# A gated fusion with layer norm: VectorE's order in a stage, the width of the bracket product, the covariance chain and the place of the constants' load

## The chip, the cores and the metric

The kernel runs on one core of one Trainium2 chip. The metric is the device time of one execution in microseconds (us). The engines are TensorE (PE in the profile, with PEld for its weight loads), VectorE (DVE), ScalarE (ACT), GpSimd (POOL) and SyncE (SP, which only issues transfers here).

## The reference

`x` has 8 batch elements of 512 tokens with 256 features, `cond` 8 rows of 256.

```
keep = cond < 0.8                           # a feature is forced where a row keeps none
x    = x + keep[:, None, :] * x             # so x times a gain of 1 or 2 per feature
attn = (cond @ Wv.T + bv) @ Wo.T + bo
h1   = gelu([x, attn] @ Wg1.T + bg1)        # 512 features into 256
g    = sigmoid(h1 @ Wg2.T + bg2)            # one number per token
f    = g * attn + (1 - g) * x
out  = x + (f - mean(f)) * rsqrt(var(f) + 1e-5) * gamma + beta
```

## The kernel before, in words

Everything that depends on the batch element alone is made in a **head**: the gains, `attn` (called `a` in the code), its centred form `a_cent`, the bias row of the gate (`bias_parts`, L746 and L563), and rows for the final sum (`row_parts`, `ln_rhs`). The head's weights and constants come by a list of transfers that SP issues at L279 to L287, one behind the other: wv, wo, the constants `consts` (a 128x128 identity, a permutation, and a few narrow columns), the first `xt`, the attn half of the gate's weights (`wg_a`), the x half (`wg_x`), wg2, the second `xt`, the first `x`. A small pack of columns, `cols`, comes by ScalarE's queue (L390).

The mean of `a` is a TensorE product with a matrix of ones (L740). VectorE turns it into the covariance columns at L554 to L557: minus the mean, `a_cent`, then two writes of -2 `a_cent` into side columns of `wg_x`. TensorE's first gate waits for the first of these writes (`cov_ready`, L778).

Then the kernel goes through **stages** s = 0 to 9, one batch element entering per stage, in an order written out by hand on each engine (`step` functions; TensorE at L851 to L891, VectorE at L649 to L694, ScalarE at L459 to L490). A batch element's 512 tokens are four tiles of 128; two tiles are a pair. Its work spans three stages:

- gate(i), L799 and L806: the gate's product for tile i, with the side columns that give means and covariances. ScalarE copies the side columns (L429) and applies gelu (L430); VectorE's logit(i), L580, multiplies with wg2 and sums.
- turn_back(j), L822: four transposes per pair of tiles that bring x back with tokens in the rows, into a pair bank of PSUM (`e_pair`). ScalarE squares it (L436). A pair bank is used again two batch elements on, so turn_back(j) of stage s waits until both combines of that pair of element s-2 are done (L814).
- tanh (L443), then VectorE's variance (L627 to L638), then GpSimd's power -1/2 (L364), the rows of the final product (`lhs`, L366) and the scale `pt` (L370). Behind them GpSimd multiplies the next x by its gains in one large product (L346).
- rows_turn, rows_high, rows_split (L832, L448, L615) turn these rows into weights `lhsT`; bracket(j), L840, adds two products of 256 columns into the pair bank; VectorE's combine(i), L609, adds the scaled x, and SP stores the result once all four combines are done (L318).

The next element's transposed x is scaled by its gains on two engines: block 0 by ScalarE (whole_k0, L400), block 1 by VectorE (whole_k1, L589). gate(0) of the next stage waits for both, and SP waits for both before it loads a later xt into the same slot.

VectorE's order in a stage s = 2 to 6 is: logit(3) of the element before, rows_split, variance, logit(0), whole_k1, combine(0), combine(1), logit(1), combine(2), combine(3), logit(2). TensorE's is: gate(0), bracket(0), bracket(1), gate(1), gate(2), turn_back(0), gate(3), rows_turn, turn_back(1). ScalarE's is: square(2), tanh, square(3), tile(0), tile(1), whole_k0, tile(2), square(0), square(1), tile(3), rows_high. Engines wait for each other by semaphores; each engine's own order is fixed.

Of the kernel before, what the change touches and what calls it, by code (L numbers as in the profile page):

```python
# [26 lines left out]
BATCH, TOKENS, D = 8, 512, 256  # L27
P = 128
KB = D // P
TILES = TOKENS // P  # L30
# [9 lines left out]
SIDE = 3  # L40
W_AT = SIDE + 1
W_END = W_AT + D
GATE_COLS = W_END + 1 + BATCH - SIDE
# [9 lines left out]
C_INDEX = C_DIM + KB  # L53
COL_PACK = C_INDEX + BATCH
K_IDENT, K_LANE = 0, P
K_NEGLO = K_LANE + BATCH
K_PERM = K_NEGLO + 1
K_TILE = K_PERM + P
K_PACK = K_TILE + TILES

# [3 lines left out]
def shape_constants():  # L64

    k = np.zeros((P, K_PACK), np.float32)
    k[:, K_IDENT:K_IDENT + P] = np.eye(P)
    for half in (0, LO):
        for b in range(BATCH):
            k[half + b, K_LANE + b] = 1.0  # L70
    perm = k[:, K_PERM:K_TILE]
    for i in range(TILES):
        mu, beta = Q_ROWS + i * PARTS, MU_ROWS + i * BETA_PARTS
        for part, half in enumerate((0, LO, 0)):
            for b in range(BATCH):
                perm[half + A_ROW + b, (b * TILES + i) * PARTS + part] = SCALE
            perm[half + GAMMA_ROW, mu + part] = SCALE
        for part, half in enumerate((0, LO)):
            perm[half + BETA_ROW, beta + part] = 1.0
        for first in [(b * TILES + i) * PARTS for b in range(BATCH)] + [mu]:  # L80
            k[first:first + PARTS, K_TILE + i] = 1.0
            k[first + 2, K_NEGLO] = -1.0
        k[beta:beta + BETA_PARTS, K_TILE + i] = 1.0
    return k


def build(nc, x, xt, wv, wo, wgx, wga, cols, consts, bg1, wg2, out, rows_dram):
# [6 lines left out]
    with ExitStack() as ctx:  # L94
        def sb(name, shape, dt=f32):
            return ctx.enter_context(nc.sbuf_tensor(name, shape, dt))
# [14 lines left out]
        cond = cols_sb[:, C_COND:C_COND + KB * BATCH].rearrange("p (k b) -> p k b", k=KB)  # L111
        ones = sb("ones", [P, P])
        perm_r = sb("perm_r", [P, P], f32r)
        lane_r = sb("lane_r", [P, BATCH, P], f32r)
# [14 lines left out]
        a_lanes = sb("a_lanes", [P, KB, P])  # L129
        neg_mean_a = sb("neg_mean_a", [P, BATCH])  # L130
        a_cent = sb("a_cent", [P, KB, BATCH])
# [145 lines left out]
        def _(sp):  # L277

            sp.dma_start(wv_sb[:].rearrange("p k e -> p (k e)"), wv).then_inc(s_wv, 16)  # L279
            sp.dma_start(wo_sb[:].rearrange("p k e -> p (k e)"), wo).then_inc(s_wo, 16)  # L280
            sp.dma_start(consts_sb[:], consts).then_inc(s_consts, 16)
            sp.dma_start(xt_sb[:, 0], xt_v[0]).then_inc(xt_loaded[0], 16)
            sp.dma_start(wg_a[:].rearrange("p k e -> p (k e)"), wga).then_inc(s_wga, 16)
            sp.dma_start(wg_x[:, :, W_AT:W_END], wgx.rearrange("p (k e) -> p k e", k=KB)).then_inc(s_wgx, 16)
            sp.dma_start(wg2_sb[:], wg2.to_broadcast([P, D])).then_inc(s_wg2, 16)
            sp.dma_start(xt_sb[:, 1], xt_v[1]).then_inc(xt_loaded[1], 16)
# [38 lines left out]
        def _(pool):  # L325
            pool.memset(ones_b[:], 1.0).then_inc(cleared, 1)  # L326
            pool.memset(bg1_lanes[:], 0.0).then_inc(cleared, 1)
            pool.memset(ones[:], 1.0).then_inc(cleared, 1)
            pool.memset(v_lanes[:], 0.0).then_inc(cleared, 1)
# [3 lines left out]
            pool.memset(wg_x[:, :, W_END:W_END + 1], 1.0 / D).then_inc(cleared, 1)  # L333
            pool.memset(minus_half[:], -0.5).then_inc(cleared, 1)
            pool.memset(lhs[:], 0.0).then_inc(lhs_cleared, 1)
            pool.wait_ge(lhs_cleared, 1)
# [52 lines left out]
        def _(act):  # L389
# [5 lines left out]
            act.wait_ge(cleared, 3)  # L395
            nc.scalar.activation(junk_a[:, 0, 0, 0:1], ones[:, 0:1], ACT.Gelu).then_inc(table_loaded, 1)
# [15 lines left out]
            nc.scalar.activation(h_bank[1][:, 0:D], bg1_lanes[:], ACT.Copy).then_inc(bg1_ready, 1)  # L412
            act.wait_ge(s_consts, 16)
            nc.scalar.activation(lane_r[:], consts_sb[:, K_LANE:K_LANE + BATCH].unsqueeze(2).to_broadcast([P, BATCH, P]), ACT.Copy).then_inc(lane_ready, 1)
            nc.scalar.activation(perm_r[:], consts_sb[:, K_PERM:K_TILE], ACT.Copy).then_inc(perm_ready, 1)
            act.wait_ge(gain_ready, 1)
            whole_k0(0, 0)
            scaled(0, 1, xT[:, 0, 1]).then_inc(first_k1_ready, 1)
            act.wait_ge(half_ready, 1)

# [79 lines left out]
        def _(dve):  # L500
            links = [0]

            def link(ins):

                links[0] += 1
                ins.then_inc(dve_link, 1)
                dve.wait_ge(dve_link, links[0])
# [6 lines left out]
            link(nc.vector.tensor_scalar(gamma_scaled[:], cols_sb[:, C_GAMMA:C_GAMMA + KB], -SCALE, None, ALU.mult))  # L514
            link(nc.vector.tensor_copy(index_f[:], cols_sb[:, C_INDEX:COL_PACK].bitcast(i32)))
            link(nc.vector.tensor_scalar(wrap[:], index_f[:], 0.0, float(D), ALU.is_lt, ALU.mult))
# [3 lines left out]

            dve.wait_ge(cleared, 9)
            dve.wait_ge(v_ready, 1)
# [30 lines left out]
            dve.wait_ge(a_sum_ready, 1)  # L553
            link(nc.vector.tensor_scalar(neg_mean_a[:], e_bank[1][:, 0:BATCH], -1.0 / D, None, ALU.mult))  # L554
            link(nc.vector.tensor_tensor(a_cent[:], aT, neg_mean_a[:].unsqueeze(1).to_broadcast([P, KB, BATCH]), ALU.add))
            nc.vector.tensor_scalar(wg_x[:, :, 0:SIDE], a_cent[:, :, 0:SIDE], -2.0, None, ALU.mult).then_inc(cov_ready, 1)
            nc.vector.tensor_scalar(wg_x[:, :, W_END + 1:GATE_COLS], a_cent[:, :, SIDE:BATCH], -2.0, None, ALU.mult).then_inc(cov_ready, 1)  # L557
            nc.vector.tensor_tensor(lanes(row_lanes, A_ROW), both(a_cent[:]), per_partition(C_GAMMA), ALU.mult).then_inc(row_lanes_ready, 1)
# [16 lines left out]
            def step(s, u):  # L575
# [20 lines left out]
                def bracket_rows(i):  # L596

                    dve.wait_ge(ln_rhs_psum, 1)
                    nc.vector.tensor_scalar(ln_rhs[:, i], bracket_bank, consts_sb[:, K_TILE + i:K_TILE + i + 1], None, ALU.mult).then_inc(ln_rhs_ready, 1)

# [11 lines left out]
                def rows_split(b):  # L612

                    dve.wait_ge(lhs_hi_ready, b + 1)
                    nc.vector.scalar_tensor_tensor(lhsT[:], lhs_hi[:].bitcast(f32), consts_sb[:, K_NEGLO:K_NEGLO + 1], lhs_bank,  # L615
                                                   ALU.mult, ALU.add).then_inc(lhsT_ready, 1)
# [32 lines left out]
                if s <= LAST:  # L649
# [11 lines left out]
                    if first:  # L661
                        x_gains(0)
                    if s < LAST:
                        whole_k1()
                    if done:
                        combine(0)
                        combine(1)
                    if s == 1:
                        bracket_rows(2)
# [29 lines left out]
        def _(pe):  # L699
# [11 lines left out]
            def wide(ap):  # L711
                return ap.unsqueeze(1).to_broadcast([P, P // BATCH, BATCH])
# [26 lines left out]
            for k in range(KB):  # L739
                last = mm(e_bank[1][:, 0:P], ones[:], wide(a_lanes[:, k, 0:BATCH]), start=(k == 0), stop=(k == KB - 1))  # L740
            last.then_inc(a_sum_ready, 1)
# [7 lines left out]
            def rows_bundle():  # L749

                pe.wait_ge(row_lanes_ready, 3)
                for k in range(KB):
                    last = mm(e_bank[3][:, k * P:(k + 1) * P], row_lanes[:, k], ident, start=(k == 0), stop=(k == KB - 1), is_transpose=True)
                last.then_inc(rows_psum, 1)

            def a_square():

                pe.wait_ge(a_sq_ready, 1)
                for k in range(KB):
                    last = mm(e_bank[1][:, P:P + BATCH], ones[:], a_sq[:, k], start=(k == 0), stop=(k == KB - 1))  # L760
                last.then_inc(ss_a_psum, 1)
# [18 lines left out]
            def step(s, u):  # L780
# [53 lines left out]
                def bracket(j):  # L834

                    pe.wait_ge(lhsT_ready, s - 1)
                    if s == SLOTS:
                        pe.wait_ge(ln_rhs_ready, TILES)
                    for i in (2 * j, 2 * j + 1):
                        last = mm(e_pair(s - 2, u, j)[:, (i % 2) * D:(i % 2 + 1) * D], lhsT[:], ln_rhs[:, i],  # L840
                                  start=False, stop=True, skip_group_check=True)
                    last.then_inc(d_ready, 1)

# [90 lines left out]
```

## Time and profile before

| what | us |
|---|---|
| median of 3 runs | 66.51 (66.48 to 67.06) |
| profiled execution | 66.81 |
| its span | 64.9 |
| TensorE busy | 57.8 (89%) |
| VectorE busy | 44.4 (68%) |
| ScalarE busy | 41.9 (65%) |
| GpSimd busy | 38.0 (59%) |

The span runs from the first to the last recorded instruction of the profiled execution; the rest of its time lies around it. Busy shares are means over a head, stages and a tail with different limits. Matmuls overlap each other, and a matmul's listed time reaches from its start to its modelled end, so the distance between ends is what one costs in a row of them.

### The profile page before, as it was taken

Reading aid. Unit: us, or ns where it says so; the run is one execution under the profiler, and the core shown is the slowest. Engines: PE = TensorE matmul, PEld = TensorE weight load, DVE = VectorE, ACT = ScalarE, POOL = GpSimd, SP = SyncE. Lnnn points to the kernel's source line nnn. Section 1 sums busy time; section 2 is a strip of 40 time slices with the busy share of each in tenths; the row PEclk is TensorE's granted clock in tenths of the full one; section 3 lists DMA queues with packets and bytes.
Section 4 is the critical chain, followed back from the end, with each engine's and each line's share of the span. In section 5 each row is a group of like instructions: output and inputs, shape, how many; then the busy total and the mean of one; then the engine's idle time right before and its main releaser. Section 6 shows DMA issues by size and latency. Waiting matters only on the chain.

```text
span 64.9 us, 1353 instructions
## 1 busy us (share of the span) xinstructions
PE 57.8 (89%) x371; PEld 50.1 (77%) x371; DVE 44.4 (68%) x198; ACT 41.9 (65%) x161; POOL 38.0 (59%) x78
## 2 busy tenths in 40 slices
PE   3998969999999999998999999999999999966900
PEld 3977848999899977996998699699869979754600
DVE  0055247796896799489579957975995796688600
ACT  0737180779889857948894796879479728912220
POOL 6910000059379979559946974995698389565000
PEclk9999999999999999999999999999999999999999
DMA  0699889659978985799199558927003400703444
GB/s 0 232 251 333 293 324 419 265 124 389 434 194 313 358 265 199 288 303 361 71 326 376 230 227 283 389 86 323 0 0 154 174 5 18 305 10 138 186 154 169
DMA packets 5072, 14.56 MB, mean 224 GB/s; under 512 B 692, under 2 KB 1224, under 8 KB 5064
## 3 DMA queue, kind: packets, MB, share of 16 engines
q1 hardware_dynamic: 4744, 14.17, 59.3%
q10 hardware_dynamic: 320, 0.30, 1.3%
q8 instruction: 3, 0.05, 0.3%
q14 instruction: 5, 0.04, 0.2%
HBM read 10.26 MB, written 4.20 MB: 223 GB/s over the span
## 4 chain that ended last, share of the span: by engine, by line
PE 30%; ACT 23%; DVE 19%; issue 11%; DMA 9%; SPq 3%; DVEq 0%
ACT junk_a L436 15%; PE bank L799 14%; DMA wg_a<-in_wga 9%; DVE xg L609 9%; PE bank L822 7%; DVE xT L589 3%; ACT bank L430 2%; ACT lhs_hi L448 2%; PE bank L806 2%; PE bank L746 2%; PE bank L847 2%; DVE cv L636 2%; DVE cc L630 2%; PE bank L840 1%; DVE cd L634 1%
## 5 line engine op out<-in xcount | busy, mean ns | idle before, releaser
L799 PE MATMUL bank<-wg_x,xT 128*128 128x260 f32 (+2 forms) x128 | 33.1, 383 | 0.0
L346 POOL TENSOR_TENSOR xg<-x_sb,xg_gain 128x1024 f32<-128x1024 f32 x8 | 19.1, 2382 | 10.2 <-DVE xg_gain L594 10.2
L799 PEld LDWEIGHTS bank<-wg_x,xT 128*128 128x128 f32 x128 | 21.9, 190 | 2.5 <-DVE z L580 0.3
L580 DVE CUSTOM_DVE_ANT_0 junk_v<-bank,wg_sb 128x256 f32<-128x256 f32 x32 | 13.4, 420 | 5.1 <-ACT bank L430 4.9
L436 ACT ACTIVATE junk_a<-bank,stat 128x256 f32<-128x256 f32 x32 | 14.9, 469 | 2.1 <-PE bank L822 2.1
L806 PE MATMUL bank<-bias_parts,lane_r 128*128 128x256 f32 x32 | 15.0, 468 | 0.0
L609 DVE SCALAR_TENSOR_TENSOR xg<-xg,pt,bank 128x256 f32<-128x256 f32 x30 | 12.9, 476 | 0.6 <-PE bank L840 0.6
L430 ACT ACTIVATE bank<-bank 128x256 f32<-128x256 f32 x32 | 12.2, 381 | 0.0
L429 ACT ACTIVATE stat<-bank 128x4 f32<-128x4 f32 (+4 forms) x32 | 5.5, 173 | 9.2 <-PE bank L806 9.0
L364 POOL TENSOR_TENSOR rs<-ve,minus_half 128x4 f32<-128x4 f32 x8 | 8.3, 1039 | 4.1 <-DVE ve L638 4.1
L822 PE MATMUL bank<-consts_sb,xT 128*128 128x128 f32 x64 | 9.9, 277 | 0.8 <-DVE xg L609 0.5
L822 PEld LDWEIGHTS bank<-consts_sb,xT 128*128 128x128 f32 x64 | 7.3, 141 | 2.4 <-DVE xg L609 2.3
L400 ACT ACTIVATE xT<-xt_sb,gain 128x512 f32<-128x512 f32 x9 | 6.3, 709 | 1.5 <-DMA xt_sb<-in_xt 1.5
L705 PE MATMUL bank<-ones_b 128*128 128x128 bf16 x65 | 5.7, 254 | 1.5 <-POOL ones_b L326 1.0
L806 PEld LDWEIGHTS bank<-bias_parts,lane_r 128*128 128x128 f32 x32 | 6.1, 189 | 0.9
L436 ACT ACTIVATION_READ_ACCUMULATOR junk_a<-bank,stat 128x1 f32 x32 | 6.2, 195 | 0.0
L705 PEld LDWEIGHTS bank<-ones_b 128*128 128x128 bf16 x65 | 4.9, 116 | 1.7 <-POOL ones_b L326 1.0
L840 PE MATMUL bank<-ln_rhs,lhsT 128*128 128x256 f32 x32 | 5.7, 295 | 0.1
L840 PEld LDWEIGHTS bank<-ln_rhs,lhsT 128*128 128x128 f32 x32 | 4.5, 189 | 0.7 <-DVE lhsT L615 0.3
L355 POOL TENSOR_SCALAR tm<-th 128x4 f32<-128x4 f32 x8 | 1.8, 230 | 5.2 <-ACT th L443 5.2
L448 ACT ACTIVATE lhs_hi<-bank 128x128 fp32r<-128x128 f32 x8 | 2.2, 272 | 2.6 <-PE bank L832 2.6
L589 DVE TENSOR_SCALAR xT<-xt_sb,gain 128x512 f32<-128x512 f32 x7 | 3.4, 482 | 0.0
(90 smaller groups left out, 59.4 us busy)
## 6 DMA issues: line engine op xcount, KB each, us to landing
xt_sb<-in_xt SPq DMA_DIRECT2D x8, 512.0 KB, 5.6
x_sb<-in_x SPq DMA_DIRECT2D x8, 512.0 KB, 5.4
out<-xg SPq DMA_DIRECT2D x6, 512.0 KB, 2.8
out<-xg SPq DMA_DIRECT2D x3, 256.0 KB, 2.0
xg_gain<-late_gain_rows SPq DMA_DIRECT2D x1, 512.0 KB, 6.8
wv_sb<-in_wv SPq DMA_DIRECT2D x1, 256.0 KB, 3.0
wo_sb<-in_wo SPq DMA_DIRECT2D x1, 256.0 KB, 3.3
wg_a<-in_wga SPq DMA_DIRECT2D x1, 256.0 KB, 6.1
```

Of the source, the lines that this page charges most:

```text
L346: pool.tensor_tensor(xg[:, b, at], x_sb[:, x_slot(b), at], xg_gain[:, b:b + 1].to_broadcast([P, step_of, D]), ALU.mult).then_inc(xg_ready, 1)
L364: pool.tensor_tensor(rs[:], ve[:, u], minus_half[:], ALU.pow).then_inc(pool_step, 1)
L400: return nc.scalar.activation(to, xt_sb[:, x_slot(b), k], ACT.Copy, scale=gain[:, k, b:b + 1])
L430: nc.scalar.activation(h_bank[h_at(s * TILES + i)][:, W_AT:W_END], h_bank[h_at(s * TILES + i)][:, W_AT:W_END], ACT.Gelu).then_inc(gelu_don ...
L436: nc.scalar.activation(junk_a[:, u, i], e_pair(b, u, i // 2)[:, (i % 2) * D:(i % 2 + 1) * D], ACT.Square, bias=stat[:, u, i, mean_at(b):me ...
L580: nc.vector.tensor_tensor_reduce(junk_v[:, i], h_bank[h_at(s * TILES + i)][:, W_AT:W_END], wg2_sb[:], 1.0, 0.0, ALU.mult, ALU.add, accum_o ...
L609: nc.vector.scalar_tensor_tensor(at, at, pt[:, u, i:i + 1], e_pair(b, u, i // 2)[:, (i % 2) * D:(i % 2 + 1) * D], ALU.mult, ALU.add).then_ ...
L705: mm(bank[1][:, P:2 * P], ones_b[:], ones_b[:], start=True, stop=True)
L799: mm(h_bank[h_at(s * TILES + i)][:, cols], x1, w, start=(n == 0), stop=False)
L806: mm(h_bank[h_at(s * TILES + i)][:, W_AT:W_END], lane_r[:, s], bias_parts[:], start=False, stop=True).then_inc(h_ready, 1)
L822: last = mm(to, xT[:, u, k, tokens], ident, start=(at == 0), stop=(at == TOKENS - P), is_transpose=True)
L840: last = mm(e_pair(s - 2, u, j)[:, (i % 2) * D:(i % 2 + 1) * D], lhsT[:], ln_rhs[:, i], start=False, stop=True, skip_group_check=True)
```

## The change

VectorE's order in a stage changes: combine(0) and combine(1) now stand ahead of whole_k1. bracket(j) is one product of 512 columns in place of two of 256. The product with ones that gives the mean of `a` uses a matrix of 2/256, so that VectorE writes the covariance columns from it directly, in one step each, and makes `a_cent` behind them. The load of `consts` moves from the third place of SP's list to behind `wg_x`; what is left in it is the identity and the permutation, and the narrow columns move into `cols`. Waits follow: ScalarE makes `lane_r` from `cols`, and copies the permutation behind its first two scalings; TensorE waits for `consts` in rows_bundle; GpSimd fills the ones later, and a_square waits for that.

```diff
             sp.dma_start(wo_sb[:].rearrange("p k e -> p (k e)"), wo).then_inc(s_wo, 16)
-            sp.dma_start(consts_sb[:], consts).then_inc(s_consts, 16)
             sp.dma_start(xt_sb[:, 0], xt_v[0]).then_inc(xt_loaded[0], 16)
             sp.dma_start(wg_a[:].rearrange("p k e -> p (k e)"), wga).then_inc(s_wga, 16)
             sp.dma_start(wg_x[:, :, W_AT:W_END], wgx.rearrange("p (k e) -> p k e", k=KB)).then_inc(s_wgx, 16)
+            sp.dma_start(consts_sb[:], consts).then_inc(s_consts, 16)
...
-            pool.memset(ones[:], 1.0).then_inc(cleared, 1)
+            pool.memset(two_over_d[:], 2.0 / D).then_inc(cleared, 1)
...
             pool.memset(minus_half[:], -0.5).then_inc(cleared, 1)
+            pool.memset(ones[:], 1.0).then_inc(cleared, 1)
...
-            act.wait_ge(s_consts, 16)
-            nc.scalar.activation(lane_r[:], consts_sb[:, K_LANE:K_LANE + BATCH].unsqueeze(2).to_broadcast([P, BATCH, P]), ACT.Copy).then_inc(lane_ready, 1)
-            nc.scalar.activation(perm_r[:], consts_sb[:, K_PERM:K_TILE], ACT.Copy).then_inc(perm_ready, 1)
+            act.wait_ge(s_cols, 16)
+            nc.scalar.activation(lane_r[:], cols_sb[:, C_LANE:C_LANE + BATCH].unsqueeze(2).to_broadcast([P, BATCH, P]), ACT.Copy).then_inc(lane_ready, 1)
             act.wait_ge(gain_ready, 1)
             whole_k0(0, 0)
             scaled(0, 1, xT[:, 0, 1]).then_inc(first_k1_ready, 1)
+            act.wait_ge(s_consts, 16)
+            nc.scalar.activation(perm_r[:], consts_sb[:, K_PERM:K_PACK], ACT.Copy).then_inc(perm_ready, 1)
...
-            link(nc.vector.tensor_scalar(neg_mean_a[:], e_bank[1][:, 0:BATCH], -1.0 / D, None, ALU.mult))
-            link(nc.vector.tensor_tensor(a_cent[:], aT, neg_mean_a[:].unsqueeze(1).to_broadcast([P, KB, BATCH]), ALU.add))
-            nc.vector.tensor_scalar(wg_x[:, :, 0:SIDE], a_cent[:, :, 0:SIDE], -2.0, None, ALU.mult).then_inc(cov_ready, 1)
-            nc.vector.tensor_scalar(wg_x[:, :, W_END + 1:GATE_COLS], a_cent[:, :, SIDE:BATCH], -2.0, None, ALU.mult).then_inc(cov_ready, 1)
+            twice_mean = e_bank[1][:, 0:BATCH].unsqueeze(1).to_broadcast([P, KB, BATCH])
+            nc.vector.scalar_tensor_tensor(wg_x[:, :, 0:SIDE], aT[:, :, 0:SIDE], -2.0, twice_mean[:, :, 0:SIDE], ALU.mult, ALU.add).then_inc(cov_ready, 1)
+            nc.vector.scalar_tensor_tensor(wg_x[:, :, W_END + 1:GATE_COLS], aT[:, :, SIDE:BATCH], -2.0, twice_mean[:, :, SIDE:BATCH],
+                                           ALU.mult, ALU.add).then_inc(cov_ready, 1)
+            link(nc.vector.scalar_tensor_tensor(a_cent[:], twice_mean, -0.5, aT, ALU.mult, ALU.add))
...
-                    if s < LAST:
-                        whole_k1()
                     if done:
                         combine(0)
                         combine(1)
+                    if s < LAST:
+                        whole_k1()
...
-                last = mm(e_bank[1][:, 0:P], ones[:], wide(a_lanes[:, k, 0:BATCH]), start=(k == 0), stop=(k == KB - 1))
+                last = mm(e_bank[1][:, 0:P], two_over_d[:], wide(a_lanes[:, k, 0:BATCH]), start=(k == 0), stop=(k == KB - 1))
...
             def rows_bundle():
 
                 pe.wait_ge(row_lanes_ready, 3)
+                pe.wait_ge(s_consts, 16)
...
                 pe.wait_ge(a_sq_ready, 1)
+                pe.wait_ge(cleared, 10)
...
-                    for i in (2 * j, 2 * j + 1):
-                        last = mm(e_pair(s - 2, u, j)[:, (i % 2) * D:(i % 2 + 1) * D], lhsT[:], ln_rhs[:, i],
-                                  start=False, stop=True, skip_group_check=True)
-                    last.then_inc(d_ready, 1)
+                    mm(e_pair(s - 2, u, j)[:], lhsT[:], ln_rhs[:, 2 * j:2 * j + 2].rearrange("p i d -> p (i d)"),
+                       start=False, stop=True, skip_group_check=True).then_inc(d_ready, 1)
```

## Rows read from the trace of the kernel before

**Rows 1.** The page: the profiled execution's span.
```profile
span 64.9 us, 1353 instructions
```

**Rows 2.** Waits of the whole kernel: who waited for whom, us in total, times, longest.
```profile
PEld bank L822 <- DVE xg L609: 2.3, 5, 0.5
```

**Rows 3.** The chain that ended last, in one stage: start us, us, what.
```profile
24.58 0.67 PE bank L822 x4
...
29.14 0.40 DVE xT L589
29.54 0.79 DVE xg L609 x2
...
30.38 0.67 PE bank L822 x4
```

**Rows 4.** Timeline of the same stage: start us, us, engine line op out<-in [idle before <-releaser].
```profile
24.78 0.87 DVE L609 SCALAR_TENSOR_TENSOR xg<-xg,pt,bank 128x256 f32<-128x256 f32 x2
...
26.17 0.60 PE L822 MATMUL bank<-consts_sb,xT 128*128 128x128 f32 x4
...
26.80 0.47 ACT L436 ACTIVATE junk_a<-bank,stat 128x256 f32<-128x256 f32 x1
...
27.64 0.23 POOL L355 TENSOR_SCALAR tm<-th 128x4 f32<-128x4 f32 x1 [0.74 <-ACT th L443]
...
28.88 1.04 POOL L364 TENSOR_TENSOR rs<-ve,minus_half 128x4 f32<-128x4 f32 x1 [0.53 <-DVE ve L638]
...
29.06 0.48 DVE L589 TENSOR_SCALAR xT<-xt_sb,gain 128x512 f32<-128x512 f32 x1
...
29.73 0.47 PE L806 MATMUL bank<-bias_parts,lane_r 128*128 128x256 f32 x1
29.99 0.23 POOL L366 TENSOR_TENSOR lhs<-tq,rs 128x24 f32<-128x24 f32 x1
...
30.31 0.38 ACT L430 ACTIVATE bank<-bank 128x256 f32<-128x256 f32 x1
30.33 2.37 POOL L346 TENSOR_TENSOR xg<-x_sb,xg_gain 128x1024 f32<-128x1024 f32 x1
```

**Rows 5.** Timeline of the head and of stage 0.
```profile
1.64 0.42 SPq L281 DMA_DIRECT2D consts_sb<-in_consts  x1
...
3.07 0.62 SPq L284 DMA_DIRECT2D wg_x<-in_wgx  x1
...
7.53 0.71 PE L740 MATMUL bank<-a_lanes,ones 128*128 128x128 f32 x4
...
8.19 1.33 ACT L400 ACTIVATE xT<-xt_sb,gain 128x512 f32<-128x512 f32 x2 [1.51 <-DMA xt_sb<-in_xt]
...
8.76 0.17 DVE L556 TENSOR_SCALAR wg_x<-a_cent 128x6 f32<-128x6 f32 x1
...
8.76 1.13 PE L746 MATMUL bank<-wg_a,a_lanes 128*128 128x256 f32 x4 [0.52 <-DMA wg_a<-in_wga]
...
9.63 0.74 PEld L799 LDWEIGHTS bank<-wg_x,xT 128*128 128x128 f32 x4
...
10.40 0.36 PEld L753 LDWEIGHTS bank<-consts_sb,row_lanes 128*128 128x128 f32 x2
...
13.44 0.48 DVE L589 TENSOR_SCALAR xT<-xt_sb,gain 128x512 f32<-128x512 f32 x1
...
13.66 2.48 POOL L346 TENSOR_TENSOR xg<-x_sb,xg_gain 128x1024 f32<-128x1024 f32 x1 [10.19 <-DVE xg_gain L594]
```

**Rows 6.** The chain again, in stages 6 and 7, where these groups don't wait.
```profile
49.57 0.44 PE bank L822 x4
...
51.01 0.47 PE bank L840 x4
```

**Rows 7.** Transfers by issue: queue, KB each, us from issue to landing.
```profile
wg_x<-in_wgx SPq DMA_DIRECT2D x1, 256.0 KB, 6.3
...
consts_sb<-in_consts SPq DMA_DIRECT2D x1, 134.5 KB, 3.8
```

More of the change, by code:

```diff
@@ L53 @@
 C_INDEX = C_DIM + KB
[L54 to L59, printed above, removed]
+C_LANE = C_INDEX + BATCH
+C_NEGLO = C_LANE + BATCH
+C_TILE = C_NEGLO + 1
+COL_PACK = C_TILE + TILES
+K_IDENT, K_PERM, K_PACK = 0, P, 2 * P
 WARM_UP, FILL_V, FILL_A, WARM_UP_SQUARES, WARM_UP_POWER = 24, 3, 4, 14, 20
@@ L66, in shape_constants @@
     k = np.zeros((P, K_PACK), np.float32)
+    narrow = np.zeros((P, COL_PACK - C_LANE), np.float32)
+    lane, neg_low, tile_rows = narrow[:, 0:BATCH], narrow[:, C_NEGLO - C_LANE], narrow[:, C_TILE - C_LANE:]
     k[:, K_IDENT:K_IDENT + P] = np.eye(P)
@@ L69, in shape_constants @@
         for b in range(BATCH):
-            k[half + b, K_LANE + b] = 1.0
-    perm = k[:, K_PERM:K_TILE]
+            lane[half + b, b] = 1.0
+    perm = k[:, K_PERM:K_PACK]
     for i in range(TILES):
@@ L80, in shape_constants @@
         for first in [(b * TILES + i) * PARTS for b in range(BATCH)] + [mu]:
[L81 to L84, printed above, removed]
+            tile_rows[first:first + PARTS, i] = 1.0
+            neg_low[first + 2] = -1.0
+        tile_rows[beta:beta + BETA_PARTS, i] = 1.0
+    return k, narrow
 def build(nc, x, xt, wv, wo, wgx, wga, cols, consts, bg1, wg2, out, rows_dram):
@@ L112, in build @@
         ones = sb("ones", [P, P])
+        two_over_d = sb("two_over_d", [P, P])
         perm_r = sb("perm_r", [P, P], f32r)
@@ L129, in build @@
         a_lanes = sb("a_lanes", [P, KB, P])
-        neg_mean_a = sb("neg_mean_a", [P, BATCH])
         a_cent = sb("a_cent", [P, KB, BATCH])
@@ L395, in _ @@
             act.wait_ge(cleared, 3)
-            nc.scalar.activation(junk_a[:, 0, 0, 0:1], ones[:, 0:1], ACT.Gelu).then_inc(table_loaded, 1)
+            nc.scalar.activation(junk_a[:, 0, 0, 0:1], two_over_d[:, 0:1], ACT.Gelu).then_inc(table_loaded, 1)
             def scaled(b, k, to):
@@ L514, in _ @@
             link(nc.vector.tensor_scalar(gamma_scaled[:], cols_sb[:, C_GAMMA:C_GAMMA + KB], -SCALE, None, ALU.mult))
-            link(nc.vector.tensor_copy(index_f[:], cols_sb[:, C_INDEX:COL_PACK].bitcast(i32)))
+            link(nc.vector.tensor_copy(index_f[:], cols_sb[:, C_INDEX:C_LANE].bitcast(i32)))
             link(nc.vector.tensor_scalar(wrap[:], index_f[:], 0.0, float(D), ALU.is_lt, ALU.mult))
@@ L519, in _ @@
                                          cols_sb[:, C_DIM:C_DIM + KB].unsqueeze(2).to_broadcast([P, KB, BATCH]), ALU.is_equal))
-            dve.wait_ge(cleared, 9)
+            dve.wait_ge(cleared, 10)
             dve.wait_ge(v_ready, 1)
@@ L598, in bracket_rows @@
                     dve.wait_ge(ln_rhs_psum, 1)
-                    nc.vector.tensor_scalar(ln_rhs[:, i], bracket_bank, consts_sb[:, K_TILE + i:K_TILE + i + 1], None, ALU.mult).then_inc(ln_rhs_ready, 1)
+                    nc.vector.tensor_scalar(ln_rhs[:, i], bracket_bank, cols_sb[:, C_TILE + i:C_TILE + i + 1], None, ALU.mult).then_inc(ln_rhs_ready, 1)
                 def combine(i, b=s - 2, u=u):
@@ L614, in rows_split @@
                     dve.wait_ge(lhs_hi_ready, b + 1)
-                    nc.vector.scalar_tensor_tensor(lhsT[:], lhs_hi[:].bitcast(f32), consts_sb[:, K_NEGLO:K_NEGLO + 1], lhs_bank,
+                    nc.vector.scalar_tensor_tensor(lhsT[:], lhs_hi[:].bitcast(f32), cols_sb[:, C_NEGLO:C_NEGLO + 1], lhs_bank,
                                                    ALU.mult, ALU.add).then_inc(lhsT_ready, 1)
@@ L907, in rows @@
         return np.ascontiguousarray(np.asarray(a).T.reshape(KB, P, D).transpose(1, 0, 2).reshape(P, KB * D))
-    consts = shape_constants()
+    consts, narrow = shape_constants()
     dims = np.arange(D, dtype=np.float32).reshape(KB, P).T
@@ L920 @@
             [columns(cond_1024), np.broadcast_to(np.asarray(L1_cond_bg2).reshape(1, 1), (P, 1)), columns(L1_cond_bv),
-             columns(L1_cond_bo), columns(L1_cond_gamma), columns(L1_cond_beta), dims, index], axis=1)),
+             columns(L1_cond_bo), columns(L1_cond_gamma), columns(L1_cond_beta), dims, index, narrow], axis=1)),
         "consts": consts,
```

## The prediction

> **What bounds the kernel now.** I read the page first: a span of 64.9 us [rows 1]. The profiled execution took 66.81 us, so 1.9 us lie around the span; the median of the runs shown, 66.51 us, is 0.3 us below it. I sum against 66.81 and take the same difference off the median.
>
> Then the waits of the whole kernel, looking for a wait of TensorE. One line stands out: the weight loads of the transposes at L822 wait for VectorE's combine at L609, five times, 2.3 us in all [rows 2]. Five is the number of stages (s=2 to 6) in which both a combine and a scaling of block 1 run. Third came the chain of one such stage [rows 3]: transposes end at 24.58 + 0.67 = 25.25; ScalarE squares, VectorE makes the variance; then VectorE scales block 1 of the next batch element (L589, 0.40 on the chain), combines two tiles (0.79), and only then may the next transposes start at 30.38. The distance 30.38 - 24.58 = 5.80 us is the stage. The scaling at L589 stands in this loop though nothing in the loop reads what it writes: TensorE wants it in the next stage. That it also costs TensorE shows in the timeline [rows 4]: the last matmul of gate(2) ends at 29.73 + 0.47 = 30.20.
>
> Outside the loop I read the head's timeline [rows 5]. TensorE is through with the mean of `a` at 7.53 + 0.71 = 8.24, starts the bias product only at 8.76, and the row says for whom it sat: 0.52 us for the transfer of wg_a. ScalarE's first scaling waited 1.51 us for the first xt. Behind that product the chain runs on along TensorE, so what is gained there is gained for all that follows.
>
> **The change part by part.**
>
> 1. *Combine ahead of the scaling.* The 0.40 us between the starts of L589 and L609 leave the loop [rows 3, 4]: 5.80 - 0.40 = 5.40. What is late next? Call C the end of the second combine and X the end of the first transposes; today X is C + 0.71 (0.04 to notice and 0.67). Four paths have to fit.
> - TensorE itself: second transposes end at 26.17 + 0.60 = 26.77, which is X + 1.52; from there to the end of gate(2) at 30.20 are 3.43; four transposes that don't wait take 0.44 [rows 6]. Sum 1.52 + 3.43 + 0.44 = 5.39. So TensorE alone allows 5.39, and the loop 5.40: almost the same.
> - The scaling now stands before the logit and combines 2 and 3. Today the second pair starts at 24.78 and ends at 25.65 [rows 4], 1.12 after C (24.53); with 0.40 before it, C + 1.52. The second transposes wait for that, and with the same 0.71 they end at C + 2.23 = X + 1.52: exactly where they end today. No cover is left here.
> - ScalarE starts square(2) at 26.80 = X + 1.55, 0.03 behind the end of those transposes [rows 4].
> - ScalarE's gelu of tile 2 runs 30.31 to 30.69 [rows 4], and square(0) may start some 0.1 before it ends, since neighbours overlap by that much here; today it waits 0.4 beyond that, and it would start about when X allows.
> The scaled block itself is late by 0.8 us at most (two combines), ending near C + 0.40; gate(0) of the next stage reads it more than a microsecond after X. SP waits for it too before it loads xt, but in SP's queue that stands behind the wait for the output of the whole stage, so nothing moves. Sum: the first of the five stages gets 0.38 (TensorE's own order ends at 30.20 + 0.44 against 31.04 by the combine), four get up to 0.40, 1.98 in all. Since three paths stand within 0.03 us of the loop, I take 0.02 off each: **1.9 us**. Bounds: 2.0 above; below, 1.0, if each second transpose stalls with its weights not loaded ahead (a stalled group takes 0.67 and not 0.44, so some 0.2 of each 0.40 is lost).
>
> 2. *Constants behind Wgx.* SP's issue of this transfer takes 0.42 (1.64 to 2.06), and the next issues follow at the same pace, so xt, wg_a and wg_x are issued about 0.46 earlier [rows 5]. The 134.5 KB landed 3.8 us after their issue, at 5.4 [rows 7], in front of all three. I take **0.40 us** for wg_a, near the issue step. TensorE bounds it above: it has 0.52 of idle there. Below, 0.1, if the transfers share the engines in such a way that only the tail of the queue gains. Cover of the rest: xt comes earlier by the same, so ScalarE's two scalings (8.19 to 9.52) end at about 9.1; the first gate's weights are loaded at 9.63 today, 9.23 then, and wg_x (issued 3.07, 6.3 to landing, so 9.37) needs at least 0.14 of the same gain [rows 5, 7]. The new wait for the constants stands on TensorE ahead of the transposition of the rows (10.40 today, 10.0 then), with all later gates behind it. As many bytes lie ahead of their end now as ahead of wg_x's today, which lands at 9.37; one issue step of 0.46 on top would be 9.83. So it holds by 0.2 to 0.6, and if it fails it costs the difference once, under 0.5 by the same step. On ScalarE the lanes come from the small column pack, which has landed before, and the permutation is copied behind the two scalings, where ScalarE has nothing to do until the first gate ends. The pack grows from 35 columns to 48 and is waited for early in the head; I charge nothing for its later landing, since of TensorE's 0.52 us of idle ahead of the bias product 0.12 are left to take it up, and what goes beyond that would come off the 0.40.
>
> 3. *One product of 512 columns per pair.* Today four products of 256 take 0.47 on the chain, so 0.12 each [rows 6]. Two of 512 stream the same columns; two weight loads go. Between nothing and half (0.24) per stage; I take 0.02, nearest to the streaming rate. In the five stages this is TensorE's time, which by part 1 isn't what ends last (5.37 against 5.40), so it is worth nothing there but a little room. In the tail two pairs are on the path: **0.03 us**.
>
> 4. *Shorter covariance chain.* Today the chain's third link writes the columns at 8.76 + 0.17 = 8.93, and TensorE first needs them at 9.63 [rows 5]; it is covered today and, with the head 0.4 earlier (9.23), still would be. With a link less it ends near 8.5. Nothing. Moving the memset of the ones, its wait and the extra tile: nothing, GpSimd has all of them done before VectorE or TensorE ask.
>
> Sum: 1.9 + 0.4 + 0.03 = 2.3 us. 66.81 - 2.3 = 64.5 for an execution like the profiled one, 66.51 - 2.3 = **64.2 us** for the median.
>
> **Rivals.** One per cent, 0.67 us, is about what a measurement of this kernel can tell from no change.
>
> (a) *The second transposes become the wait.* For it: combine 3 ends exactly when they want it, by the working above. Against: even stalled they end where they end today. It decides if C to combine 3 takes over 1.55. Gain of part 1 then 1.0, total 1.4: 65.1 us.
>
> (b) *The head gives nothing.* For it: transfers overlap, xt's landing is late and wg_a follows it. Against: 134.5 KB less lie ahead of both. Gain 1.9: 64.6 us.
>
> (c) *The scaling loses time at its new place, a little.* Today it starts at 29.06, inside the power on GpSimd (28.88 to 29.92), and takes 0.48, as it does at 13.44, where GpSimd was idle at first [rows 4, 5]. At its new place (from about 29.85, in today's time) it meets the short GpSimd product at 29.99, the next one, and then the large product that starts at 30.33. If it had to wait for the two short ones, about 0.34 to 0.4, this moves combine 3, and through it the second transposes, by as much: the whole gain of part 1 is gone but 0.05 or so per stage. 65.8 us.
>
> (d) *The scaling waits for the large product: slower.* The same with the large product (2.37 us) queued right behind the short ones without a gap: the scaling would end near 33.1, 2.8 us later, and five stages would each grow by 2.8 - 0.4 = 2.4, in all 12 us, less 0.4: about 78 us. It decides by whether GpSimd's product at 29.99 gets going ahead of the scaling, which has 0.14 us in hand. Against it: in the head the two did meet, the scaling at 13.44 to 13.92 and the large product at 13.66; the scaling took its usual 0.48 and GpSimd's product 2.48 in place of 2.37 [rows 4, 5]. What gave way there was GpSimd, by 0.11.
>
> The Trainium skill, "SBUF — State Buffer", section "Who interferes with whom", says that VectorE's copies and tensor-scalar operations can take a pair of ports that is also GpSimd's, and that whichever instruction is issued first holds it to its end while the other fully blocks. By that rule (d) is possible, and also the harmless order: GpSimd's short products wait some 0.3 us for the scaling, which GpSimd's idle time (0.74 us before its row at 27.64, [rows 4]) takes up. The trace agrees only in part, as the scaling ran unchanged inside the 1.04 us power.
>
> **How the numbers follow.** Forecast 0.66, (a) 0.12, (b) 0.08, (c) 0.08, (d) 0.06. Faster by over 1%: forecast, (a) and (b), 0.86. Within 1%: (c), 0.08. Slower: (d), 0.06. The forecast's own range is 63.7 (the upper bounds together: 2.0 + 0.52 + 0.24 = 2.8) to 64.8 (1.6 from part 1 and 0.1 from part 2). Stretched over (b) and (a), with 0.3 beyond (a) for a head that gains nothing as well, it is 63.7 to 65.4; left out are (c) and (d).
>
> **What would show it.** Right: a stage near 5.4 us in the chain; the waits of L822 for L609 nearly gone, or moved from the first transposes to the second; L589 not on the chain; the bias product starting near 8.3. Wrong: a stage of 5.6 or more; L589 longer than 0.48 us or starting late; a wait for the constants ahead of the rows' transposition; a bias product still at 8.7, which fells part 2.

## The result and the profile after

The changed kernel took 64.31 us (median of 4 runs, 64.22 to 64.41) against 66.74 us for the kernel before on the same chip (4 runs, 66.48 to 67.06): 2.43 us less, a ratio of 0.969 with a 95% interval of 0.965 to 0.973. The profiled executions differ by 66.81 - 64.22 = 2.59 us. In two later comparisons, on chips 14 and 4, the same two kernels stood at 64.57 against 66.46 (ratio 0.970, 0.966 to 0.974) and at 64.28 against 66.13 (0.973, 0.968 to 0.978), so the difference is nearer to 1.9 us there. Medians, ratios and intervals, here and below, leave out the few executions (at most two of a kernel's) that were marked slow.

The page of the changed kernel:

```profile
span 62.3 us, 1323 instructions
...
PE 56.4 (91%) x355; PEld 49.1 (79%) x355; DVE 44.2 (71%) x197; ACT 41.9 (67%) x161; POOL 39.0 (63%) x79
...
PE 82%; ACT 5%; DVE 5%; issue 3%; POOL 0%; DVEq 0%; POOLq 0%
```

The last line is the share of each engine in the chain that ended last. It ran through ScalarE, VectorE and TensorE in turns before; now TensorE has 82% of it. The chain in stages 3 and 4, beside [rows 3] (start us, us, what; the line numbers have moved: L805 and L812 are the gate, L828 the transposes, L845 the bracket):

```profile
23.63 0.45 PE bank L828 x4
24.08 0.87 PE bank L805 x4
...
25.18 0.44 PE bank L828 x4
...
26.61 0.47 PE bank L845 x2
...
29.05 0.44 PE bank L828 x4
...
32.02 0.50 PE bank L845 x2
...
34.52 0.44 PE bank L828 x4
```

The transposes of the first pair end at 24.08, 29.49 and 34.96: stages of 5.41 and 5.47 us in place of 5.80. They take 0.44 and not 0.67, as nothing makes them wait; the wait of L822 for the combine [rows 2] has no successor in the list of waits. Five stages, from 18.67 to 45.85, by windows (TensorE, loads, VectorE, ScalarE, GpSimd busy, granted clock, transfers):

```profile
18.67:24.08 5.41, 5.41 (x32) 4.80 (x32) 4.38 (x23) 4.52 (x20) 4.85 (x10) 1.00 0.95 302
...
29.49:34.96 5.47, 5.47 (x32) 4.87 (x32) 4.69 (x24) 4.51 (x20) 4.62 (x8) 1.00 0.81 298
...
40.40:45.85 5.45, 5.45 (x32) 4.84 (x32) 4.63 (x22) 4.53 (x20) 4.56 (x8) 1.00 0.34 139
```

TensorE is busy for the whole of each stage (busy time equals the stage's length in all five). From the end of stage 1's first transposes to that of stage 6's it takes 45.85 - 18.67 = 27.18 us; before it was 48.46 - 19.43 = 29.03. That is 1.85 us.

The timeline of stage 3, which answers to [rows 4]:

```profile
27.91 0.87 DVE L613 SCALAR_TENSOR_TENSOR xg<-xg,pt,bank 128x256 f32<-128x256 f32 x2
...
28.69 0.48 DVE L593 TENSOR_SCALAR xT<-xt_sb,gain 128x512 f32<-128x512 f32 x1
28.83 0.42 PEld L828 LDWEIGHTS bank<-consts_sb,xT 128*128 128x128 f32 x4
28.84 0.41 POOL L368 TENSOR_TENSOR lhs<-tq,rs 128x24 f32<-128x24 f32 x1
```

The combines now start right behind the logit, the transposes' weights load while the scaling (L593) still runs, and the scaling takes its 0.48 us. What gave way is GpSimd's short product L368, 0.41 us where [rows 4] show 0.23.

The head, beside [rows 5]:

```profile
6.77 1.33 ACT L402 ACTIVATE xT<-xt_sb,gain 128x512 f32<-128x512 f32 x2 [0.84 <-DMA xt_sb<-in_xt]
...
7.55 0.71 PE L744 MATMUL bank<-a_lanes,two_over_d 128*128 128x128 f32 x4
...
8.11 1.03 PE L750 MATMUL bank<-wg_a,a_lanes 128*128 128x256 f32 x4
8.37 0.16 DVE L558 SCALAR_TENSOR_TENSOR wg_x<-a_lanes,bank 128x6 f32<-128x6 f32 x1 [0.87 <-PE bank L744]
...
8.76 0.84 PEld L805 LDWEIGHTS bank<-wg_x,xT 128*128 128x128 f32 x4
...
9.63 0.36 PEld L758 LDWEIGHTS bank<-consts_sb,row_lanes 128*128 128x128 f32 x2
```

The bias product follows the mean of `a` at 8.11 with no wait for wg_a, and ends at 9.14 where it ended at 9.89: 0.75 us. So the pair of profiled executions splits into 0.75 for the head and 1.85 for the stages.

The transfers, beside [rows 7] (us from issue to landing):

```profile
wg_a<-in_wga SPq DMA_DIRECT2D x1, 256.0 KB, 5.2
wg_x<-in_wgx SPq DMA_DIRECT2D x1, 256.0 KB, 5.4
...
consts_sb<-in_consts SPq DMA_DIRECT2D x1, 128.0 KB, 5.1
```

wg_a, issued at 2.10, landed at 7.3 and not 8.7. That is 1.4 us earlier, of which 0.49 is the earlier issue (2.59 before, 2.10 now).

### The profile page after: what moved, and what is told of

Same layout as the page of the kernel before. It is cut to its first block, busy times and chain, and to the rows that moved or that the text cites. A ratio compares the mean times of both kernels' runs of the same rounds, so it can differ in the third digit from the quotient of the medians.

```text
span 62.3 us, 1323 instructions
## 1 busy us (share of the span) xinstructions
PE 56.4 (91%) x355; PEld 49.1 (79%) x355; DVE 44.2 (71%) x197; ACT 41.9 (67%) x161; POOL 39.0 (63%) x79
## 4 chain that ended last, share of the span: by engine, by line
PE 82%; ACT 5%; DVE 5%; issue 3%; POOL 0%; DVEq 0%; POOLq 0%
PE bank L805 44%; PE bank L828 10%; PE bank L812 6%; PE bank L845 5%; PE bank L709 4%; ACT junk_a L439 3%; DVE xg L613 3%; PE bank L722 3%; PE bank L736 2%; PE bank L851 2%; PE bank L750 1%; ACT bank L433 1%; PE bank L744 1%; PE bank L838 1%; ACT xg L498 1%
## 5 line engine op out<-in xcount | busy, mean ns | idle before, releaser
L805 PE MATMUL bank<-wg_x,xT 128*128 128x260 f32 (+2 forms) x128 | 33.1, 383 | 0.0
L805 PEld LDWEIGHTS bank<-wg_x,xT 128*128 128x128 f32 x128 | 22.4, 190 | 3.0 <-DVE z L584 0.3
L812 PE MATMUL bank<-bias_parts,lane_r 128*128 128x256 f32 x32 | 15.0, 469 | 0.0
L828 PE MATMUL bank<-consts_sb,xT 128*128 128x128 f32 x64 | 9.6, 272 | 0.0
L828 PEld LDWEIGHTS bank<-consts_sb,xT 128*128 128x128 f32 x64 | 7.3, 141 | 0.5
L812 PEld LDWEIGHTS bank<-bias_parts,lane_r 128*128 128x128 f32 x32 | 6.1, 189 | 0.9
L845 PE MATMUL bank<-ln_rhs,lhsT 128*128 128x512 f32 x16 | 5.6, 424 | 0.1
L593 DVE TENSOR_SCALAR xT<-xt_sb,gain 128x512 f32<-128x512 f32 x7 | 3.4, 480 | 0.0
L619 DVE SCALAR_TENSOR_TENSOR lhsT<-lhs_hi,cols_sb,bank 128x128 fp32r<-128x128 f32 x8 | 2.8, 344 | 0.9 <-ACT lhs_hi L451 0.7
```

What stands on the lines that cost most here:

```text
L805: mm(h_bank[h_at(s * TILES + i)][:, cols], x1, w, start=(n == 0), stop=False)
L812: mm(h_bank[h_at(s * TILES + i)][:, W_AT:W_END], lane_r[:, s], bias_parts[:], start=False, stop=True).then_inc(h_ready, 1)
L828: last = mm(to, xT[:, u, k, tokens], ident, start=(at == 0), stop=(at == TOKENS - P), is_transpose=True)
L845: mm(e_pair(s - 2, u, j)[:], lhsT[:], ln_rhs[:, 2 * j:2 * j + 2].rearrange("p i d -> p (i d)"), start=False, stop=True, skip_group_check=T ...
```

## The experiments

The medians of these kernels spread by 0.5 to 1 us from execution to execution, and so each was also read from its profiled execution, at the same marks.

**The swap alone.** The kernel before with one edit:

```diff
-                    if s < LAST:
-                        whole_k1()
                     if done:
                         combine(0)
                         combine(1)
+                    if s < LAST:
+                        whole_k1()
```

> The kernel before with one edit: the two combines of the first pair stand ahead of the scaling of block 1. Theory (the scaling sat in the loop of a stage, and five stages lose it): each of the five stages falls from 5.80 to about 5.44 us, 1.8 to 1.9 us in all, so 64.6 to 64.9 where the kernel before has 66.5 to 66.7; the transposes' waits for the combine vanish. Rival (the stages were paced by what the other parts of the change touch, the width of the product above all): under 0.5 us.

63.98 us (three executions, 63.79 to 64.46) against 66.17, a ratio of 0.967 (0.960 to 0.973). In its trace the first transposes end at 24.44, 29.87, 35.30, 40.73 and 46.21: stages of 5.43 to 5.48 us. The theory holds and the rival falls: this edit alone gives the stages all that they gain, with the old brackets of two products per pair.

**The constants back in the third place.**

```diff
             sp.dma_start(wo_sb[:].rearrange("p k e -> p (k e)"), wo).then_inc(s_wo, 16)
+            sp.dma_start(consts_sb[:], consts).then_inc(s_consts, 16)
...
-            sp.dma_start(consts_sb[:], consts).then_inc(s_consts, 16)
```

> The changed kernel with the load of the constants back in the third place of SP's list; the narrow columns stay in the small pack. Theory (the place in the list alone makes the head's gain): the bias product starts about 0.65 us later than in the changed kernel, near 8.7 us, and the whole is 0.6 to 0.75 us slower than the changed kernel, 64.9 to 65.1. Rival (the shape of the old transfer did it, 1076 bytes in each row and not 1024): the first xt and wg_a still land near 6.7 and 7.3 us, and at most 0.2 us is lost.

64.83 us (two executions, 64.61 and 65.04), a ratio of 0.978 (0.971 to 0.985) to the kernel before; the interval is wide and reaches the changed kernel's, so this median does not size the loss. In its trace:

```profile
8.38 1.33 ACT L402 ACTIVATE xT<-xt_sb,gain 128x512 f32<-128x512 f32 x2 [2.47 <-DMA xt_sb<-in_xt]
...
9.01 1.13 PE L750 MATMUL bank<-wg_a,a_lanes 128*128 128x256 f32 x4 [1.11 <-DMA wg_a<-in_wga]
```

The first xt lands near 8.3 and TensorE waits 1.11 us for wg_a, with rows of 1024 bytes as with 1076. With the constants behind `wg_x`, wg_a has landed by 7.9 us in every trace; here it lands at 9.0. So it is the place in the list and not the shape. The bias product starts 0.9 us later than in the changed kernel's first trace, where 0.65 was expected.

**Two products per bracket again.**

```diff
-                    mm(e_pair(s - 2, u, j)[:], lhsT[:], ln_rhs[:, 2 * j:2 * j + 2].rearrange("p i d -> p (i d)"),
-                       start=False, stop=True, skip_group_check=True).then_inc(d_ready, 1)
+                    for i in (2 * j, 2 * j + 1):
+                        last = mm(e_pair(s - 2, u, j)[:, (i % 2) * D:(i % 2 + 1) * D], lhsT[:], ln_rhs[:, i],
+                                  start=False, stop=True, skip_group_check=True)
+                    last.then_inc(d_ready, 1)
```

> The changed kernel with the bracket as two products of 256 columns per pair again. The working before the result: 0.03 us slower in the tail and nothing in the stages. Theory now, from the chain after the change (0.46 to 0.50 us per stage for two products of 512, 0.47 for four of 256): no difference, within 0.05 us, and the same 5.4 us per stage. Rival (TensorE is now what paces a stage, so the two weight loads saved count five times): 0.1 to 0.3 us slower.

64.37 us against 66.17 (0.970, 0.965 to 0.974). The median doesn't resolve 0.1 us, but the trace does: the four products take 0.47 us on the chain of a stage, as the two of 512 do (0.46 to 0.50):

```profile
27.12 0.47 PE bank L846 x4
```

From the end of the bias product to the start of the last copy it takes 49.83 us against 49.81. The rival falls: the weight loads that the change saves were hidden already.

**The covariance columns in three links again.**

```diff
-            nc.vector.scalar_tensor_tensor(wg_x[:, :, 0:SIDE], aT[:, :, 0:SIDE], -2.0, twice_mean[:, :, 0:SIDE], ALU.mult, ALU.add).then_inc(cov_ready, 1)
...
+            link(nc.vector.tensor_scalar(neg_mean_a[:], e_bank[1][:, 0:BATCH], -0.5, None, ALU.mult))
+            link(nc.vector.tensor_tensor(a_cent[:], aT, neg_mean_a[:].unsqueeze(1).to_broadcast([P, KB, BATCH]), ALU.add))
+            nc.vector.tensor_scalar(wg_x[:, :, 0:SIDE], a_cent[:, :, 0:SIDE], -2.0, None, ALU.mult).then_inc(cov_ready, 1)
```

> The changed kernel with the covariance columns made in three links again (minus the mean, the centred form, then the columns). The working before the result: no difference, as the third link was covered. Theory now (the head moved by more than was forecast, so the first gate's weights are asked for at 8.76 us, and the third link would write them near 8.95): the first gate starts some 0.2 us later and the whole is 0.15 to 0.25 us slower. Rival (cover is left): within 0.05 us.

64.51 us against 66.17 (0.971, 0.965 to 0.977), which tells nothing at this size. The trace:

```profile
8.39 1.03 PE L750 MATMUL bank<-wg_a,a_lanes 128*128 128x256 f32 x4
...
9.07 0.17 DVE L560 TENSOR_SCALAR wg_x<-a_cent 128x6 f32<-128x6 f32 x1
...
9.31 0.74 PEld L805 LDWEIGHTS bank<-wg_x,xT 128*128 128x128 f32 x4 [0.30 <-issue]
```

The first gate's weights load 9.31 - 8.39 = 0.92 us behind the start of the bias product, after 0.30 us of idle and right behind the third link; in the changed kernel it is 8.76 - 8.11 = 0.65. On the marks, 49.94 us against 49.81: 0.13 us reach the end, just under the 0.15 to 0.25 expected. The theory holds in kind: the cover is gone, and the rival's 0.05 us is passed.

**The changed kernel, the swap alone and the change without the swap on one chip.** The last is the changed kernel with whole_k1 ahead of the combines again.

> The changed kernel itself, so that it stands beside the others on one chip. In the traces so far the head varies from execution to execution: the weight loads of the product for v take 333 ns each up to some moment between 3.9 and 6.9 us and 190 ns behind it, and everything on TensorE up to the mean of a shifts with that. Theory (the head's part of the change gains only where wg_a lands behind the mean of a): 0.2 to 0.6 us faster than the kernel with the swap alone, on the medians. Rival (the head's part gains what one pair of traces showed): 0.75 us faster.

> The kernel before with the two combines ahead of the scaling, once more, on the same chip as the changed kernel and the one without the swap. Stages 2 to 6 near 5.43 us each and 1.8 to 1.9 us off the kernel before, as in its first run; in the head, a wait of TensorE for wg_a of 0.3 to 0.9 us unless its clock rises late.

> The changed kernel with the scaling of block 1 ahead of the two combines again. Theory (the parts add up): stages of 5.80 us, 1.85 us slower than the changed kernel, so 0.2 to 0.6 us faster than the kernel before. Rival (the other parts need the swap, or it them): another sum than that by over 0.3 us.

64.57, 64.54 and 66.02 us, where the kernel before has 66.46. Without the swap the rest of the change gains 0.44 us (ratio 0.993, 0.990 to 0.996). With the swap these medians show nothing of it: 1.92 for the swap and 0.44 for the rest stand beside 1.89 for both. This speaks for the rival on the sum, so changed kernel and swap alone were run again, on another chip:

> The changed kernel once more, for its median beside the swap alone. Traces so far: the head's new order lands wg_a near 7.5 us on the mean of six traces and near 8.5 in the old order (four traces), while the bias product ends near 9.3 against 9.65, as the mean of a is then what is late. Theory (the head's part is worth about that difference): 0.2 to 0.5 us faster than the swap alone. Rival (what the head gains is taken back behind it): no difference, within 0.15 us, as the last pair of medians had it.

> The kernel before with the two combines ahead of the scaling, once more, for its median beside the changed kernel. Theory (head worth 0.35 us): 0.2 to 0.5 us slower than the changed kernel. Rival: the same within 0.15 us.

64.28 and 64.56 us. Both sets together (11 executions of the changed kernel, 12 of the swap alone) have medians of 64.47 and 64.56 us. So the medians show less than 0.1 us of the head's part beside the swap, and with executions 0.8 us apart they can't tell that from nothing, nor from 0.25. The traces say where it goes. The second column is the time of the eight weight loads of the product for v, which stands at the front of TensorE's work in the head; wg_a's landing is its issue and its time to landing; the last column runs from the end of the bias product to the start of the last copy.

| kernel | loads of v, us | mean of `a` done | wg_a lands | bias product | to the last copy, us |
|---|---|---|---|---|---|
| before | 1.45 | 8.24 | 8.7 | 8.76 to 9.89 | 51.68 |
| swap_only | 0.97 | 7.75 | 8.3 | 8.35 to 9.48 | 49.84 |
| swap_again | 0.97 | 7.57 | 7.9 | 7.96 to 9.09 | 50.21 |
| swap_more | 1.56 | 8.30 | 8.0 | 8.14 to 9.20 | 49.97 |
| consts_third | 1.30 | 7.90 | 9.0 | 9.01 to 10.14 | 49.79 |
| changed | 1.43 | 8.26 | 7.3 | 8.11 to 9.14 | 49.81 |
| changed_again | 1.78 | 8.57 | 6.7 | 8.41 to 9.44 | 49.79 |
| changed_more | 1.55 | 8.28 | 7.6 | 8.12 to 9.15 | 49.77 |
| two_products | 1.78 | 8.74 | 7.7 | 8.58 to 9.61 | 49.83 |
| long_chain | 1.78 | 8.55 | 7.8 | 8.39 to 9.42 | 49.94 |
| no_swap | 0.99 | 7.72 | 7.9 | 7.96 to 9.09 | 51.68 |

With the constants behind, wg_a lands at 7.5 on the mean (six rows) against 8.4 (five rows). But the mean of `a` is done at 8.35 on the mean in those six and at 7.95 in the five, and the bias product needs both. So the end of the bias product moves by 0.25 us only, from 9.56 to 9.31. Rows whose loads of v took about as long give much the same: 9.14 and 9.15 (changed, changed_more) beside 9.89 and 9.20 (before, swap_more), and 9.09 (no_swap) beside 9.48 and 9.09 (swap_only, swap_again). That is 0.2 to 0.4 us on the mean, with single pairs between 0 and 0.75. The last column says the same whatever the head: 1.8 to 1.9 us for the swap, so by the marks the parts add up. In two executions of the swap alone it is longer, 50.21 (a wait for the third xt) and 49.97 (three links again, with an early bias product).

**TensorE relieved.** The changed kernel without the bias row's product in stages 2 to 6:

```diff
-                    mm(h_bank[h_at(s * TILES + i)][:, W_AT:W_END], lane_r[:, s], bias_parts[:], start=False, stop=True).then_inc(h_ready, 1)
+                    if 2 <= s < LAST:
+                        last.then_inc(h_ready, 1)
+                    else:
+                        mm(h_bank[h_at(s * TILES + i)][:, W_AT:W_END], lane_r[:, s], bias_parts[:], start=False, stop=True).then_inc(h_ready, 1)
```

> The changed kernel without the product that adds the bias row to the gate (four per stage, 0.12 us each) in stages 2 to 6; the output of those elements lacks that row. It takes 0.48 us per stage off TensorE and nothing off the other engines. Theory (the loop through ScalarE and VectorE, 5.40 us by the working before the result, stands right behind TensorE's own 5.44): a stage falls to about 5.40 and no further, 0.2 us in all, and the transposes wait for the combine again. Rival (TensorE alone paces a stage, with room behind it): 4.96 us per stage, 2.4 us in all.

64.10 us against 66.46 (0.962, 0.959 to 0.966), and 0.47 less than the changed kernel beside it. On the marks, from the end of the bias product to the start of the last copy, it takes 49.59 us, 0.22 less than the changed kernel: the 0.2 us expected. Its chain in stage 3:

```profile
23.45 0.67 PE bank L831 x4
...
26.90 0.16 DVE cc L634
...
28.00 0.80 DVE xg L613 x2
28.80 0.04 issue
28.84 0.67 PE bank L831 x4
```

28.84 - 23.45 = 5.39 us, with the transposes waiting for the combine again, as they did in [rows 3] but without the scaling in between. Some 0.5 us of TensorE's work taken out of a stage buys 0.02 to 0.08 us of it. Right behind TensorE stands the loop, at its forecast length. Both pairs' transposes wait for combines here, ten times in five stages, so the wait that rival (a) names is close too:

```profile
PEld bank L831 <- DVE xg L613: 3.5, 10, 0.5
```

**The third xt earlier.**

```diff
+            sp.dma_start(xt_sb[:, 2], xt_v[2]).then_inc(xt_loaded[2], 16)
             sp.wait_ge(gain_rows_ready, 1)
             sp.dma_start(rows_dram, gain_rows[HALF:BATCH]).then_inc(gain_rows_stored, 16)
-            sp.dma_start(xt_sb[:, 2], xt_v[2]).then_inc(xt_loaded[2], 16)
```

> The changed kernel with the load of the third xt issued ahead of SP's wait for the gain rows, some 5 us earlier. One trace (the swap alone, second run) had both scalings of stage 1 wait 0.35 to 0.40 us for it. Theory (an early head runs into the landing of the third xt): that wait is gone wherever it was, 0.1 to 0.3 us faster on the median, and the head itself unchanged. Rival (the wait was one execution's): no difference within 0.15 us, or slower by up to 0.3 us where the earlier transfer delays the first x or the second xt.

64.34 us against the changed kernel's 64.28 on the same chip: no difference, as the rival has it. The wait that it is meant to remove was seen in one trace of fourteen, the second of the swap alone:

```profile
18.02 0.72 ACT L400 ACTIVATE xT<-xt_sb,gain 128x512 f32<-128x512 f32 x1 [0.35 <-DMA xt_sb<-in_xt]
18.02 0.49 DVE L589 TENSOR_SCALAR xT<-xt_sb,gain 128x512 f32<-128x512 f32 x1 [0.40 <-DMA xt_sb<-in_xt]
```

**Three more warm-up products.**

```diff
-WARM_UP, FILL_V, FILL_A, WARM_UP_SQUARES, WARM_UP_POWER = 24, 3, 4, 14, 20
+WARM_UP, FILL_V, FILL_A, WARM_UP_SQUARES, WARM_UP_POWER = 27, 3, 4, 14, 20
```

> The changed kernel with 27 and not 24 warm-up products at its start, which fill the 0.3 us in which TensorE stands idle ahead of the product for v (from 3.7 to 4.0 us). In the changed kernel's traces the weight loads of that product are slow (333 ns) up to a moment between 5.3 and 6.9 us. Theory (when the clock rises has nothing to do with that gap): the same spread, and the median within 0.15 us of the changed kernel's 64.5. Rival (the gap puts the rise off): loads of 190 ns from near 4 us on, the mean of a done near 7.6 and not 8.2 to 8.7, and a median 0.3 to 0.7 us faster.

64.05 us (63.74 to 64.42) against 66.45, a ratio of 0.966 (0.961 to 0.970): 2.4 us faster than the kernel before. The changed kernel had 2.4 us in its first comparison (4 runs) and 1.9 in the two longer ones, and its intervals overlap with this one; the two weren't run side by side, so a gain over the changed kernel is not shown. The weight loads of the product for v, by line: nanoseconds least, median and most, then the first and the last start. First this kernel, then the changed one, then the one with two products per bracket:

```profile
L722 PEld LDWEIGHTS bank<-cols_sb,wv_sb x8: 191/192/252, 4.0 to 4.9; 128*128 128x128 f32 x8
```

```profile
L722 PEld LDWEIGHTS bank<-cols_sb,wv_sb x8: 191/289/333, 4.0 to 5.3; 128*128 128x128 f32 x8
```

```profile
L722 PEld LDWEIGHTS bank<-cols_sb,wv_sb x8: 288/333/338, 4.0 to 5.4; 128*128 128x128 f32 x8
```

Here seven of the eight loads are fast, the mean of `a` is done at 7.88 and the bias product runs from 7.72 to 8.75, the earliest of all traces. Of the 0.39 us that this is ahead of the changed kernel, 0.27 reach the last copy: the first gate's weights load at 8.58, after 0.24 us of idle and right behind ScalarE's two scalings (7.15 to 8.47), which are the next late thing.

That the gap in TensorE's work is what puts the rise of its clock off is not shown. It is one trace. Three executions with 24 products had fast loads too, and in one of them, swap_only, the weight loads had stood idle for 0.43 us just before, while the loads were slow in changed_again behind 0.33 us.

## Why the prediction was right, and where it wasn't

**The swap.** Forecast 1.9 us, measured 1.85 by the marks, and by the medians of the swap alone 2.19, 1.92 and 1.57. The loop of 5.40 us was there, 5.39 in the run that uncovered it. What ends a stage was misjudged by a hair: the forecast let the loop pace the stages with TensorE's own sum of 5.39 just under it, and TensorE paces all five. The 5.39 was read in a stage whose gate has 258 columns; there it came out at 5.41, and with 260 and 262 columns it is 5.44 to 5.47. (The working has a slip that changes nothing: 31.04 - (30.20 + 0.44) is 0.40, not 0.38.) The second transposes don't wait: rival (a) did not come. Its price, 65.1 us, would have shown as transposes of 0.67.

**The rivals at VectorE's and GpSimd's ports.** (c) and (d) did not come: the scaling was first, and GpSimd's product at 28.84 took 0.18 us longer than in [rows 4] and ended 0.1 us behind the scaling's end. The Trainium skill, "SBUF — State Buffer", section "Who interferes with whom", says that whichever instruction issues first gets the shared ports for its whole length and that the other fully blocks. This row agrees in who gave way, and not in how much: a product held until the scaling's end at 29.17 and then taking its 0.23 us would have ended at 29.40, and it ended at 29.25. The row of the power of -1/2, inside which the scaling ran unhindered before [rows 4], does not agree.

**The constants' place.** Forecast 0.40 us. The direction was right and the term was sized by the wrong quantity: the issue step of 0.46. In the profiled pair wg_a landed 1.4 us earlier, on the means of the table 0.9. And the ceiling, 0.52 us of TensorE's idle, was one execution's: the profiled pair gained 0.75 at the end of the bias product, 0.65 by its start and 0.1 because its weights were loaded ahead (1.03 us in place of 1.13). What the forecast took as fixed was the moment at which the mean of `a` is done. It lies between 7.57 and 8.74 us, and in most executions of the new order it is what ends last. So the gain is 0.44 us in the medians without the swap and not resolved in those with it. Rival (b), a gain of 1.9 us in all, is thus what two of three comparisons show, by another way than the one it named: wg_a does come earlier, and something else is late. The constants themselves, which the forecast had landing between 9.37 and 9.83, landed at 8.3 (3.24 + 5.1), long before TensorE asked for them at 9.63.

**The product of 512 columns.** Forecast 0.03 us in the tail, measured 0.02 on the marks, which is no difference. That the two loads saved in a stage were hidden was right.

**The covariance chain.** Forecast nothing; undoing it cost 0.13 us. The step that failed is the cover: it was reckoned with the first gate 0.4 us earlier, and the gate came 0.87 us earlier (9.63 to 8.76).

Summed: 1.85 for the stages and 0 to 0.75 for the head, where 1.9 and 0.4 stood. The stages' term was right for nearly the reason given. That the first comparison's 2.43 us lies so close to the 2.3 forecast is in part luck: its head gained 0.75 in the profiled pair, and the two later comparisons have 1.9. What stays open is why the slow loads of the product for v last longer in nearly all traces of the new order with 24 warm-up products (1.43 us and more in seven of eight, the two that the table leaves out among them) than in the old order (two of five). Chance can't be excluded with so few, and nothing in the order of the transfers was shown to reach TensorE's loads.

## What to carry to other kernels

Where an engine's list puts work for the next stage between two links of the loop that paces this one, moving it behind the loop can give back its length, up to the next engine's own sum: here 0.37 of 0.40 us per stage. Reckon that sum for the widest stage and not for the narrowest. A transfer that lands earlier is worth only what separates it from the next late thing, so read that second thing in several executions before giving it a size. And when cover is called enough, reckon it again with the gain that is forecast doubled.

## What the runs showed of the hardware

In the head the same instruction has two speeds: weight loads of 190 and of 333 ns. In the slow traces they start every 0.21 us ((1.78 - 0.33) / 7 by the table), in the fast ones every 0.11 ((0.97 - 0.19) / 7), a factor of about two. The windows of the profile give a granted clock of 1.00 there, but the first clock record of a trace, the rise to 1.00, stands at 5.0 us in the changed kernel's first trace and between 3.7 and 6.7 us in the others (the expectations put these moments 0.2 us too late), and the loads are slow up to it. So the clock is at the lower of its two levels (1.2 GHz) until then and at 2.4 GHz behind it. In the changed kernel's first trace TensorE's matmuls had followed one another from 0.98 us to 3.93, and its weight loads stood idle for 0.48 us ahead of the product for v. Up to 0.8 us of the eight loads' time hangs on that moment, more than the head's edits gained in any median.

Taking 128 KB out of the way brought wg_a forward by 0.9 us on the mean and by 1.4 in the profiled pair: two to three times the 0.42 us that issuing that transfer takes.
